# Four stacked conditional linear layers: two fixed weights multiplied into one matrix on the chip, batches taken singly

### What is the reference?

```python
# per batch b; x is 128 x 512, W* are 512 x 512
x1 = x  + x @ W0.T + b0 + (x @ (2*mask[b] - 1)) * coeff[b]             # layer 0
x2 = x1 + x1 @ W1.T + 0.5 * (x1 @ A1[i1[b]]) @ B1.T                    # layer 1, rank 32
x3 = x2 + x2 @ W2.T + b2 + 2.0 * (x2 @ A2[i2[b]].T) @ B2[i2[b]].T      # layer 2, rank 16
out = x3 + (x3 @ B3[i3[b]].T) @ A3[i3[b]].T                            # layer 3, rank 16
```

### Which lines change?

Layers 1 and 2 are multiplied out. On the chip the kernel forms G = (I+W1)(I+W2), R1 = 0.5*B1 carried through (I+W2), P2 = (I+W1) applied to the eight A2 adapters, and T = the A2 adapters seen through B1. A batch then has x3 = x1*G + (x1*A1)*R1 + (x1*P2 + (x1*A1)*T)*B2 + b2, in natural layout with 512 output columns; batches are no longer paired. The low-rank factors are rounded and corrected in small steps on 32 partitions. x comes in twice: as 32x32-block rows that VectorE turns, and as rows for the sum. The adapter rows of layers 2 and 3 are split on the chip, stored to DRAM and read back in copies over the partitions. E is built in place in the mask's buffer (a ring of three now, shared with the raw W1 and W2), and GpSimd makes all of E's remainder and that of x.

```diff
...
-            def turned(layer, p, src, w, second, fill):
-                for o in range(C):
-                    if (layer == 1) == (o >= 2):
-                        pe.wait_ge(l_done, 8 * p + o - 1 + 4 * (layer - 1))
-                    elif p or layer == 2:
-                        pe.wait_ge(x3_kept, C * p + o - 1)
-                    cols = slice(o * P, (o + 1) * P)
                     for c in range(C):
-                        if p == 0 and o == 0:
-                            if c < POOL_BLOCKS[layer]:
-                                pe.wait_ge(w_lo[layer][0], c + 1)
-                            else:
-                                pe.wait_ge(w_lo[layer][1], c + 1 - POOL_BLOCKS[layer])
-                        pe.matmul(ps_l[o % 2], w[0][:, c, cols], src[0][:, c, :], start=(c == 0), stop=False)
-                        pe.matmul(ps_l[o % 2], w[0][:, c, cols], src[1][:, c, :], start=False, stop=False)
-                        pe.matmul(ps_l[o % 2], w[1][:, c, cols], src[0][:, c, :], start=False, stop=False)
-                    if o == 0:
-                        pe.wait_ge(low_done, low_number[layer, p] + 1)
-                        if layer == 1:
-                            pe.wait_ge(row_done["b1"], 1)
-                        else:
-                            pe.wait_ge(row_done["b2"], p + 1)
-                    pe.matmul(ps_l[o % 2], second[:, cols], low_sb[:, :], start=False, stop=True)\
-                        .then_inc(l_ready, 1)
-                    fill(o)
...
-            keep_busy(20)
-            x_turn(0)
-            x_turn(1)
-            keep_busy(8)
-            natural(0, lambda: keep_busy(10))
-            natural(1)
-            x1_turn(1)
-            for p in range(NPAIR):
-                layer1(p)
-                if p + 1 < NPAIR:
-                    natural(2 * p + 2)
-                layer2(p)
-                if p + 1 < NPAIR:
-                    natural(2 * p + 3)
-                layer3(p)
...
+            def xt_rest(b):
+                pool.wait_ge(xt_hi, b + 1)
+                nc.gpsimd.tensor_tensor(xt[b % 2][1][:, :, :], xt_whole[:, :, :], xt[b % 2][0][:, :, :].bitcast(F32),
+                                        ALU.subtract).then_inc(xt_lo, 1)
+            def load_blocks(p):
                 if p >= 2:
+                    sp.wait_ge(x_turned, 2 * p - 2)
+                src = x[2 * p:2 * p + 2].rearrange("b (k s) (a j) -> a s (b k) j", s=32, j=P)
+                for a in range(C):
+                    sp.dma_start(x_blocks[p % 2][32 * a:32 * a + 32, :, :, :].rearrange("s b k j -> s (b k) j"), src[a])\
+                      .then_inc(blocks_in[p % 2], 16)
...
+            def e_rest(b, h):
+                pool.wait_ge(e_hi, 2 * b + h + 1)
+                nc.gpsimd.tensor_tensor(e_lo_sb[b % 2][:, HALF[h], :], raw[mask_slot(b)][:, HALF[h], :],
+                                        e_hi_sb[b % 2][:, HALF[h], :].bitcast(F32), ALU.subtract).then_inc(e_lo, 1)
+            def b2_keep():
+                pool.wait_ge(b2_done, 1)
+                for s in range(2):
+                    pool.dma_start(b2_dram[s].rearrange("b r o -> (b r) o"), b2_st[s]).then_inc(b2_kept, 16)
+            def b2_spread():
+                pool.wait_ge(b2_kept, 32)
+                for at, s in ((0, 1), (16, 1), (32, 0), (48, 0), (96, 0), (112, 0)):
+                    pool.dma_start(r2_st[at:at + R2, :, :], b2_dram[s].rearrange("b r o -> r b o")).then_inc(r2_in, 16)
+                pool.wait_ge(r2_cleared, 1)
+                pool.wait_ge(bias2_done, 1)
+                for s, t in enumerate((bias2_hi, bias2_lo)):
+                    pool.dma_start(r2_st[64 + s:65 + s, :, :],
+                                   t[64:65, :].unsqueeze(1).broadcast_to([1, B, D])).then_inc(r2_in, 16)
...
+            def g_rows(i):
+                bank = ps_g[i % 2]
+                cols = slice(i * P, (i + 1) * P)
+                pe.wait_ge(tr_done, number["w1", i] + 1)
+                if i >= 2:
+                    pe.wait_ge(gp_done, i - 1)
+                for c in range(C):
+                    pe.wait_ge(w2_hi, c + 1)
+                    pe.matmul(bank[:, :], w1n[:, 0, c, cols], w2t[:, 0, c, :], start=(c == 0), stop=False)
+                    pe.matmul(bank[:, :], w1n[:, 1, c, cols], w2t[:, 0, c, :], start=False, stop=False)
+                for c in range(C):
+                    if i == 0:
+                        pe.wait_ge(w2_lo["pool" if c % 2 == 0 else "dve"], c // 2 + 1)
+                    last = pe.matmul(bank[:, :], w1n[:, 0, c, cols], w2t[:, 1, c, :], start=False, stop=(c == C - 1))
+                last.then_inc(gp_ready, 1)
...
+            def p2_rows(i):
+                bank = ps_low3[:, i * P:(i + 1) * P]
+                cols = slice(i * P, (i + 1) * P)
+                if i == 0:
+                    pe.wait_ge(a2_done, 1)
+                for c in range(C):
+                    pe.matmul(bank, w1n[:, 0, c, cols], a2t[:, 0, c, :], start=(c == 0), stop=False)
+                    pe.matmul(bank, w1n[:, 1, c, cols], a2t[:, 0, c, :], start=False, stop=False)
+                    last = pe.matmul(bank, w1n[:, 0, c, cols], a2t[:, 1, c, :], start=False, stop=(c == C - 1))
+                if i == C - 1:
+                    last.then_inc(p2_ready, 1)
...
+            def low(b):
+                pe.wait_ge(tr_done, number["x1", b] + 1)
+                if b == 0:
+                    pe.wait_ge(a1_done, 1)
+                    pe.wait_ge(p2_done, 1)
+                    pe.wait_ge(t_done, 1)
+                for c in range(C):
+                    last = pe.matmul(ps_low[:, 0:2 * S], al[:, c, b, :], x1t[b % 2][:, c, :],
+                                     start=(c == 0), stop=(c == C - 1))
                 last.then_inc(low_ready, 1)
+            def low_y2(b):
+                pe.wait_ge(s1_hi, b + 1)
+                pe.wait_ge(s1_done, b + 1)
+                pe.matmul(ps_low[:, HI], t_st[:, b, :], s1[:, :], start=False, stop=True, skip_group_check=True)\
+                  .then_inc(y2_ready, 1)
+            def main(b, half):
+                bank = ps_g[b % 2]
+                xh = [x1t[b % 2][:, c, HI] for c in range(C)]
+                xl = [x1t[b % 2][:, c, LO] for c in range(C)]
+                if half == 0:
+                    if b == 0:
+                        pe.wait_ge(gp_done, C + 1)
+                    if b >= 2:
+                        pe.wait_ge(o_done, b - 1)
                     for c in range(C):
+                        pe.matmul(bank[:, :], xh[c], g_mat[:, 0, c, :], start=(c == 0), stop=False,
+                                  skip_group_check=True)
+                        pe.matmul(bank[:, :], xl[c], g_mat[:, 0, c, :], start=False, stop=False,
+                                  skip_group_check=True)
+                else:
                     for c in range(C):
+                        pe.matmul(bank[:, :], xh[c], g_mat[:, 1, c, :], start=False, stop=False,
+                                  skip_group_check=True)
+            def x3_rest(b):
+                bank = ps_g[b % 2]
+                pe.matmul(bank[:, :], s1[:, :], r1_st[:, :], start=False, stop=False, skip_group_check=True)
+                pe.wait_ge(s2_hi, 2 * b + 2)
+                pe.wait_ge(s2_done, b + 1)
+                if b == 0:
+                    pe.wait_ge(ones_set, 2)
+                    pe.wait_ge(r2_in, 16 * 8)
+                pe.matmul(bank[:, :], s2[:, :], r2_st[:, b, :], start=False, stop=True, skip_group_check=True)\
+                  .then_inc(x3_ready, 1)
+            def low3(b):
+                pe.wait_ge(tr_done, number["x3", b] + 1)
+                if b == 0:
+                    pe.wait_ge(b3_done, 1)
+                for c in range(C):
+                    last = pe.matmul(ps_low3[:, 0:2 * S], bl[:, c * B + b, :, :], x3t[:, c, :],
+                                     start=(c == 0), stop=(c == C - 1))
+                last.then_inc(low3_ready, 1)
+            def out_rest(b):
+                pe.wait_ge(s3_hi, b + 1)
+                pe.wait_ge(s3_done, b + 1)
+                if b == 0:
+                    pe.wait_ge(r3_in, 16 * 6)
+                pe.matmul(ps_g[b % 2][:, :], s3[0:96, :], r3_st[0:96, b, :], start=False, stop=True,
+                          skip_group_check=True).then_inc(o_ready, 1)
...
+            keep_busy(10)
+            w1_turn(0)
+            w1_turn(1)
+            keep_busy(4)
+            g_rows(0)
+            w1_turn(2)
+            w1_turn(3)
+            g_rows(1)
+            g_rows(2)
+            b1_turn()
+            g_rows(3)
+            r1_rows()
+            natural(0, 0)
+            natural(0, 1)
+            p2_rows(0)
+            p2_rows(1)
             x1_turn(0)
+            p2_rows(2)
+            p2_rows(3)
+            t_rows()
+            natural(1, 0)
+            natural(1, 1)
+            for k in range(B):
+                low(k)
+                if k:
```

(231 more changed lines are left out.)

1002 lines of the change are left out of this document (413 added, 589 removed).

### What did one profiled run look like?

The page is one execution under the profiler, slowest core; times in us unless marked ns, Lnnn a source line. Parts: engine busy times, 40 slices in busy tenths (PEclk is TensorE's granted clock), DMA queues, the critical chain, the costliest instruction groups (busy, mean ns, idle before and its releaser), DMA issues.

```text
span 133.0 us, 2300 instructions
## 1 busy us (share of the span) xinstructions
PE 115.3 (87%) x782; PEld 104.5 (79%) x782; DVE 94.5 (71%) x150; ACT 70.8 (53%) x140; POOL 33.1 (25%) x28
## 2 busy tenths in 40 slices
PE   2918998399979499999999989899999999999950
PEld 2906875299957398878989979799899899989930
DVE  0046889995799998899989988859499266236251
ACT  3006658714790199585766678427836722334510
POOL 2237499910196000000707002400330000000000
PEclk9996589977999999999999999999999999999996
DMA  3899999987979934005999250242250004000004
GB/s 111 131 396 393 298 320 292 389 209 206 259 204 352 308 59 94 0 13 172 214 397 259 15 118 0 84 118 42 40 117 6 0 0 158 0 7 0 0 0 158
DMA packets 22529, 19.75 MB, mean 148 GB/s; under 512 B 13846, under 2 KB 13974, under 8 KB 22518
## 3 DMA queue, kind: packets, MB, share of 16 engines
q1 hardware_dynamic: 22326, 19.21, 48.9%
q0 software_dynamic: 192, 0.40, 2.5%
HBM read 15.93 MB, written 2.10 MB: 136 GB/s over the span
## 4 chain that ended last, share of the span: by engine, by line
PE 47%; DVE 24%; DMA 9%; ACT 8%; issue 7%; SPq 3%; ACTq 0%; DVEq 0%
DMA raw<-in_mask_Bx4096x_ik_dram 9%; PE ps_l L398 8%; PE ps_l L400 7%; PE ps_l L399 7%; DVE e_sum L686 5%; PE ps_low L379 4%; PE ps_low L372 4%; PE ps_a L358 3%; PE ps_a L354 3%; PE ps_a L355 3%; PE ps_t L324 2%; PE ps_l L407 2%; ACT e_hi L502 2%; DVE a_st L775 2%; DVE x1t_lo L672 2%
## 5 line engine op out<-in xcount | busy, mean ns | idle before, releaser
L279 POOL TENSOR_TENSOR e_lo<-e_sum,e_hi 128x1024 fp32r<-128x1024 f32 (+1 forms) x7 | 16.2, 2315 | 56.7 <-ACT e_hi L502 56.7
L686 DVE SCALAR_TENSOR_TENSOR e_sum<-raw,coeff,w0t 128x1024 f32<-128x1024 int32 (+1 forms) x18 | 22.8, 1278 | 2.4 <-DMA raw<-in_mask_Bx4096x_ik_dram 2.2
L502 ACT ACTIVATE e_hi<-e_sum 128x1024 fp32r<-128x1024 f32 (+1 forms) x18 | 17.3, 963 | 11.9 <-DVE e_sum L686 8.1
L398 PE MATMUL ps_l<-x1t_hi,w1t_hi 128*128 128x256 f32 x64 | 19.3, 302 | 0.1
L398 PE MATMUL ps_l<-x2t_hi,w2t_hi 128*128 128x256 f32 x64 | 18.7, 292 | 0.0
L400 PE MATMUL ps_l<-x1t_hi,w1t_lo 128*128 128x256 f32 x64 | 18.6, 291 | 0.0
L399 PE MATMUL ps_l<-x1t_lo,w1t_hi 128*128 128x256 f32 x64 | 18.6, 291 | 0.0
L400 PE MATMUL ps_l<-x2t_hi,w2t_lo 128*128 128x256 f32 x64 | 18.1, 283 | 0.0
L399 PE MATMUL ps_l<-x2t_lo,w2t_hi 128*128 128x256 f32 x64 | 18.1, 283 | 0.0
L521 ACT ACTIVATE x3t_whole<-ps_l,b_sb 128x256 f32<-128x256 f32 x16 | 7.5, 471 | 16.8 <-PE ps_l L407 16.8
L696 DVE TENSOR_TENSOR e_lo<-e_sum,e_hi 128x1024 fp32r<-128x1024 f32 x10 | 13.8, 1398 | 1.3 <-ACT e_hi L502 1.3
(11 more groups left out here) (79 smaller groups left out, 262.5 us busy)
## 6 DMA issues: line engine op xcount, KB each, us to landing
raw<-in_mask_Bx4096x_ik_dram SPq DMA_DIRECT2D x16, 512.0 KB, 6.9
x_in<-in_x_dram SPq DMA_DIRECT2D x4, 512.0 KB, 5.0
raw<-in_L_cond_W_dram SPq DMA_DIRECT2D x4, 512.0 KB, 10.7
out_dram<-out_sb SPq DMA_DIRECT2D x8, 256.0 KB, 2.3
rows_in<-rows_in SPq DMA_DIRECT2D x12, 128.0 KB, 2.3
w0t<-in_L_cond_W_dram SPq DMA_DIRECT2D x2, 512.0 KB, 6.3
a_in<-in_L_cond_lora_A_dram SPq DMA_DIRECT2D x8, 64.0 KB, 2.1
b_sb<-in_L_cond_b_dram POOLq DMA_DIRECT2D x1, 256.0 KB, 6.0
```

Of the source, the lines that this page charges most:

```text
L279: nc.gpsimd.tensor_tensor(e_lo_sb[b % 2][:, part, :], e_sum_sb[b % 2][:, part, :], e_hi_sb[b % 2][:, part, :].bitcast(F32), ALU.subtract)\
L398: pe.matmul(ps_l[o % 2], w[0][:, c, cols], src[0][:, c, :], start=(c == 0), stop=False)
L502: act.activation(e_hi_sb[b % 2][:, part, :], e_sum_sb[b % 2][:, part, :], ACT.Copy)\
L686: dve.scalar_tensor_tensor(e_sum_sb[b % 2][:, part, :], raw[i % RAW][:, part, :].bitcast(I32), coeff2[:, b:b + 1], w0t[:, part, :], ALU.mu ...
```

### How long did it take before?

| | |
|---|---|
| time, median of 3 | 135.13 us (133.79 to 136.79) |
| span of the profiled execution | 133.0 us |
| TensorE (PE) busy | 115.3 us (87%) |
| VectorE (DVE) busy | 94.5 us (71%) |
| ScalarE (ACT) busy | 70.8 us (53%) |
| GpSimd (POOL) busy | 33.1 us (25%) |
| chain that ended last | PE 47%, DVE 24%, DMA 9%, ACT 8%, issue 7% |
| DMA | 19.75 MB, mean 148 GB/s |
| 0 to 15 us, moved by DMA | 264 GB/s, DMA share 0.87 |
| 15 to 30 us, moved by DMA | 299 GB/s, DMA share 1.00 |
| DVE correction of a low-rank tile, 32x128 | 338 ns each |
| POOL subtraction, 128x1024 | 2434 ns each |

### What was predicted before the run?

It took the in-order steps of VectorE and ScalarE, waiting on each other and TensorE, to bound the loop, not TensorE's 8 us. Start near 39 us, five batches at 10, three at 7, and 5 for the tail give 115 us, between 104 and 129.

### Faster or slower?

Run time went up by 36.8%.

The changed kernel takes 184.29 us (183.70 to 184.96), the kernel before 135.96 us in the same comparison: a ratio of 1.368, 95% interval 1.359 to 1.377. The forecast was 115 us.

A forecast was written before the change was run, and what follows sets the result against it.

The forecast's parts named there:

- TensorE needs 8 us a batch instead of 12: Batch loop: 27 matmuls of 512 columns, 8 of 256 and 9 small ones per batch, about 8 us of TensorE against 12.
- The loop starts near 39 us: Setup before the batch loop: weights land by about 10 us, then TensorE's setup products with waits; loop starts near 39 us.
- TensorE's setup work after the weights (about 25 us): Before the loop: G and R1 14 us, two products of layer 0 5.5, carried adapters about 6.
- From the start, 10 us a batch: Batch loop, from its start near 39 us: five batches at 10 us each, then three at 7.
- 10 us a batch while E is built: Batch loop: VectorE and ScalarE, in fixed order, wait for each other and TensorE in the low-rank chain; about 10 us.
- VectorE's steps (7.6 us) and ScalarE's (7): Per batch: VectorE's E halves, four 512-column and six small steps, 7.6 us; ScalarE's two E roundings and about eight others, 7.
- The last batches, forecast at 7 us: End of the loop, last three batches, E no longer being built: 6 to 8 us each, summed at 7.
- The strongest way to slower: Loop and start: engines alternating, 14 us for each of six batches, first x3 delayed to 50: about 142 us; slower 0.10.

### Why was the prediction wrong?

The change made the kernel 48 us slower mainly because the adapters of all eight batches came late, a cost that the forecast's sum put at nothing. Forming the matrices P2 and T and the adapter stacks needs every batch's adapters before the first batch can pass, while the kernel before picked them for one pair at a time behind running matmuls. With 9 plain loads in place of the 40 indexed ones (those whose address is read from the indices at run time), and without the way of two adapter sets through DRAM, the changed kernel took 148.0 us instead of 184.3: 36.3 of 48.3 us. Plain loads alone took 164.8, no copies alone 160.1; the two savings, 19.5 and 24.2, overlap. That version leaves computation out, so it measures the cost of delivery and is no kernel to use. The steps of the forecast:

- *TensorE needs 8 us a batch instead of 12.* About right in size, and it did not help. With the E work of the loop left out, on top of the two edits, a batch took 9.0 us, 8.7 of them TensorE's. In the change it took 12.0 to 12.8, no less than the 12 that the forecast had counted for the kernel before.
- *The loop starts near 39 us.* This step failed first. It summed TensorE's setup work after the weights (about 25 us) and did not ask when each operand would be issued. The first low-rank product, with which the loop begins, started at 59.5 us. TensorE waited 10.6 us for B1, which stood in SyncE's queue behind eight indexed loads of 1.3 us each and a mask; it waited 2.5 us more for x1 of batch 0; and soon after that wait the granted clock fell, to 0.55 from 54.7 to 59.4 us, where the 12 products of layer 0 for batch 1 took 4.7 us, while those for batch 0 had taken 2.7.
- *From the start, 10 us a batch.* This step failed most: the sum lets batch 0 pass as soon as the loop starts, with no term for the delivery of the adapters. Two more waits came inside the first two batches. One was 20.7 us, because VectorE and ScalarE stood in program order at the stack of layer 3's B3 adapters: its last load was issued at 65.4 us, and work on it began at 76.2. Without the copies through DRAM beside it the last B3 data was there 2.0 us after its issue, and this wait was 8.9 us. The other was 14.9 us for layer 3's rows, which were stored to DRAM (8.5 us until landing, after 82.7) and then read back until 110.7. The sum had neither, 35.6 us in all.
- *10 us a batch while E is built.* Too small by 2 us. The forecast counted VectorE's steps (7.6 us) and ScalarE's (7) and added for waits. The sums of work were right: with delivery mended VectorE was busy 8.0 us a batch and ScalarE 6.6. Too small was what it added for the order: building and rounding E stood ahead of the low-rank steps, and TensorE waited 1.8 to 2.1 us before most x3 products. With the same instructions in another order, on top of the two edits, a batch took 10.2 us and the kernel 140.1 instead of 148.0. The build of E was also longer, 1783 against 1355 ns, stretched by GpSimd's work (below). The last batches, forecast at 7 us, took 9.75, 8.45 and 7.1 in the change.
- *The strongest way to slower: VectorE and ScalarE without overlap, and copies that delay the first x3 to 50 us, 142 us together.* The second half named the right part of the kernel, but not the way it acted and with the wrong size: the first x3 product started at 85.9 us, held by the B3 stack, whose loads layer 2's copies had slowed, and not by a wait for those copies, and the first output product at 110.8, held by layer 3's copies. It was priced without the queue that feeds the copies and without the DMA traffic that they add. Of the first half a part came: a batch took 12.0 us and not 14, with the chain that ended last running mostly over VectorE and ScalarE in turn.

The account: 115 forecast, 20.5 for the later start (59.5 less 39), 35.6 for the two waits, 11.9 for longer batches and tail (87.9 us behind the start without the two waits, where 76 was forecast) and 1.3 from the span of the profiled execution, 183.0 us, to the median time give 184.3.

That the change would not have gained with delivery alone mended is shown by the 148.0 us against 135.3; with the better order of the loop on top it took 140.1, still slower than before. In the 148.0 us remain the later start of the loop (first low-rank product at 50.9 us, at 26.5 before the change) and the 12 us a batch. With B1's loads alone issued earlier the kernel took 182.3 us: TensorE then waited 9.1 us for x1 of batch 0 instead, so B1 by itself did not set the start. Not settled: how much of the start could be hidden by a different order of loads with the indexed picks kept, which was not tried; and how far the saving by plain loads comes from fewer issues and how far from fewer, larger transfers.

### To carry to other kernels

When a change moves work from each batch to a setup for all batches, list every operand of the setup with the place where its load is issued, and cost the issue queue like an engine; here 40 small indexed loads, 0.8 to 1.3 us each on the issue queue with the reading of their indices, held up the first batch, while the kernel before, where such loads are spread over the run, shows no wait of TensorE for one of them. Look behind such loads for in-order engines: a stack that is needed late (layer 3's) blocked a step that was ready, because it stood ahead of it. A lower sum of TensorE's work is worth only what the order of the other engines lets through.

### What did the runs show of the hardware?

VectorE's operations with two SBUF inputs were stretched by GpSimd's subtractions at the same time. A build of E, 1.27 us by itself, took 5.22 at one place of the changed kernel and 2.08 at another (timeline, VectorE and GpSimd):

```profile
94.18 5.22 DVE L817 SCALAR_TENSOR_TENSOR raw<-raw,coeff,w0t 128x1024 f32<-128x1024 int32 x1
...
94.72 1.30 POOL L318 TENSOR_TENSOR xt_lo<-xt_whole,xt_hi 128x512 fp32r<-128x512 f32 x1
...
95.98 2.33 POOL L323 TENSOR_TENSOR e_lo<-raw,e_hi 128x1024 fp32r<-128x1024 f32 x1
...
131.02 2.39 POOL L323 TENSOR_TENSOR e_lo<-raw,e_hi 128x1024 fp32r<-128x1024 f32 x1 [3.33 <-ACT e_hi L630]
...
132.41 2.08 DVE L817 SCALAR_TENSOR_TENSOR raw<-raw,coeff,w0t 128x1024 f32<-128x1024 int32 x1
```

In the loop, a build that met 1.00 us of GpSimd's work took 2.08, one that met 0.73 took 1.81; both ended 1.08 us after GpSimd's operation, and the long one 1.09 us after the second of its two. The other way round, a build that was already running when a subtraction began (54.98 against 55.64 us) kept its 1.28 us, and the subtraction took 2.87 instead of about 2.35. The Trainium skill, "SBUF — State Buffer", section "SBUF: two separate sides", says that VectorE with two SBUF inputs and a GpSimd operation that reads SBUF contend for one port pair as an exclusive lock and do not share its bandwidth; by that rule the later operation waits until the earlier one ends, and the trace agrees in the cases of 2.08, 1.81 and 2.87 us. In the long case it agrees in size alone: 1.27 us and the two subtractions, 1.30 and 2.33, make 4.90, but the build began at 94.18, ahead of the first of them at 94.72. GpSimd was then still issuing copies (until 94.71); beside such issues alone other builds took 1.28 us (82.51), so why this one did not come through first stays open.

Small loads were slowed by the copies beside them: B3's 32 KB loads landed in a median of 7.2 us with the copies and 2.1 us without. The four stores of 256 KB to DRAM on GpSimd's queue took 4.7 to 8.5 us to land.
